# Fewer weight pieces in the forward rows, comparisons in four plain operations, and another order in the last phase

### Which function is being tuned?

```python
def _dtw_cost(D):                       # forward rows
    ...
            r = d_ij + jnp.minimum(jnp.minimum(up, left), diag)
...
def _backtrack(R, T1, T2):              # backward rows
    ...
        choice = jnp.argmin(jnp.stack([cd, cu, cl]))
...
def fp4_quant_dequant(x):               # blocks of 16
    scale = jnp.maximum(jnp.max(jnp.abs(xb), axis=-1, keepdims=True) / 6.0, 1e-12)
    idx = jnp.searchsorted(_MID, jnp.abs(xb / scale))
    return (_GRID[idx] * jnp.sign(xb / scale) * scale).reshape(shape)
...
x = x + _L0_xattn_ref(ctx_1024, _layernorm(x, axis=-1))
x = x + _L0_ffn_ref(_layernorm(x, axis=-1), w_gate, w_up, w_down)
```

### What was edited?

Forward chunks after the first held 16 - 5 weight pieces in their 8 rows; now each row holds one, between minimum and scan. The order of the weight pieces becomes an explicit list. Two small block-scale operations of each weight unit go from VectorE to GpSimd, and the reciprocal is done along with another piece. The comparisons become four operations after rows 3 to 6: ScalarE first writes the rows times `below` to `lowered`, two plain operations compare with it, one joins the codes, and one makes `gr`, which TensorE and ScalarE made in a pair of matmuls and an activation. The late code correction goes from ScalarE to GpSimd. The last two pairs of forward rows hand on no edge.

```diff
-CODE_ROWS = (1, 2, 3, 4, 5)
+CODE_ROWS = (3, 4, 5, 6)
+FILLED = (0, 2, 4, 6, 8, 10, 12, 14)
...
     if chunk < CHUNKS_:
-        return [p for p in range(2 * rows_of(chunk)) if p % 2 == 0 or not chunk or p // 2 not in CODE_ROWS]
+        return [p for p in FILLED if p < 2 * rows_of(chunk)]
...
+        if step == 0:
+            out, reached = over[:, 0:rows, ::-1], u[:, u0:u0 + rows, 1:1 + CW]
...
+                dve.wait_ge(rows_lowered, chunk + 1)
+                last = nc.vector.tensor_tensor(out, lowered[:, 0:rows, 0:CW], reached, ALU.is_ge)
...
+        elif step == 1:
+            out = above[:, h, 0:rows, CW + 1:1:-1]
...
+                last = nc.vector.tensor_tensor(out, lowered[:, 0:rows, 1:1 + CW], left, ALU.is_lt)
...
+            nc.vector.scalar_tensor_tensor(gr[:, chunk * CH + 1:chunk * CH + 1 + rows, :], above[:, h, 0:rows, 2:CW + 3],
+                                           1.0 / KCODE, above[:, h, 0:rows, 1:CW + 2],
+                                           ALU.add, ALU.subtract).then_inc(compared, 1)
...
+        def lower(chunk):
+
+            r0 = chunk % NCH * CH
+            act.wait_ge(row_done, (chunk + 1) * CH)
+            nc.scalar.activation(lowered[:, :, :], R[:, r0:r0 + CH, :], ACT.Identity,
+                                 scale=c["below"][:, 0:1]).then_inc(rows_lowered, 1)
...
                 fill.scalar(act, chunk, pair)
-                if pair == 0 and chunk > 1:
-                    keep_turns(chunk - 2)
-                if pair == 3 and chunk:
-                    for group in late_groups(chunk - 1):
-                        after(group)
...
+                if pair == 0 and chunk:
+                    lower(chunk - 1)
...
+    def gpsimd(self, pool, chunk):
...
+            nc.gpsimd.tensor_scalar(small["div"][:, 0:nb], small["max"][:, 0:nb], (1 + 2.0 ** -23) / 6.0, 1e-12,
+                                    ALU.mult, ALU.max).then_inc(self.bounded[n], 1)
+            nc.gpsimd.tensor_scalar(small["scale"][:, 0:nb], small["max"][:, 0:nb], -WS / 6.0, -WS * 1e-12,
+                                    ALU.mult, ALU.min).then_inc(self.bounded[n], 1)
```

In the last phase the first alignment waits for each part of its path by itself, a Silu activation runs ahead of its first use, some steps of the first two tiles change places, and the end is reordered:

```diff
+            if n == T - 1:
+                turn_h(n - 1)
             if inside(n, -2):
                 store(n - 2, b - (t < 2), (t - 2) % NT)
-            if inside(n, -1):
+            if inside(n, -1) and n < T - 1:
                 turn_h(n - 1)
...
         down(T - 3)
+        down(T - 2)
         turn_h(0)
-        down(T - 2)
         turn_h(1)
         down(T - 1)
```

More of the change, by code:

```diff
@@ L67, in constant_tiles @@
         level=sb("level", [PD, 1 + 2 * CW], F32), sense=sb("sense", [PD, 1], F32), place=sb("place", [PD, 1], F32), below=sb("below", [PD, 1], F32),
-        minus_ident=sb("minus_ident", [P, P], F16), code_plus=sb("code_plus", [PD, PD], F16),
-        code_minus=sb("code_minus", [PD, PD], F16), one=sb("one", [P, 1], F32),
+        minus_ident=sb("minus_ident", [P, P], F16), one=sb("one", [P, 1], F32),
         forced=sb("forced", [P, NT // 2, B], F32),
@@ L95, in make_constants @@
                     ("shift_on", 0.0), ("big_edge", 0.0), ("last_edge", 1.0), ("zero_edge", BIG),
-                    ("minus_ident", 0.0), ("code_plus", 0.0),
-                    ("code_minus", 0.0), ("one", 1.0), ("band", 0.0), ("swap", 0.0), ("gather", 1.0)):
+                    ("minus_ident", 0.0), ("one", 1.0), ("band", 0.0), ("swap", 0.0), ("gather", 1.0)):
         fill(c[name][:, :], v)
@@ L116, in make_constants @@
     between()
-    for name, value in (("minus_ident", -1.0), ("code_plus", KCODE), ("code_minus", -KCODE)):
+    for name, value in (("minus_ident", -1.0),):
         t = c[name]
@@ L527, in __init__ @@
         self.last = sb("last", [PD, 1 + CW])
+        self.lowered = sb("lowered", [PD, CH, 1 + CW])
         self.ended = es.enter_context(nc.semaphore("rings_ended"))
@@ L571, in rows_of @@
     return min(CH, ROWS - chunk * CH)
-def above_by(chunk):
-    return sum(-(-rows_of(c) // (CH // 2)) for c in range(chunk))
 def late_groups(chunk):
@@ L593, in sem @@
         return es.enter_context(nc.semaphore("f_" + name))
-    Dr, R, u, above = rings.Dr, rings.R, rings.u, rings.above
+    Dr, R, u, above, lowered = rings.Dr, rings.R, rings.u, rings.above, rings.lowered
     over = es.enter_context(nc.sbuf_tensor("f_over", [PD, CH, CW], F16))
[L597 to L600, removed]
+    min_done, row_done, shifted, placed, compared, codes_done, rows_lowered = (
+        sem(n) for n in ("min_done", "row_done", "shifted", "placed", "compared", "codes_done", "rows_lowered"))
     d_loaded = rings.loaded
@@ L614, in compare @@
     def compare(dve, chunk, step):
[L620 to L627, removed]
-                dve.wait_ge(codes_done, chunk)
[L630 to L641, removed]
+        rows, h = rows_of(chunk), chunk % 2
@@ new lines, in compare @@
+        r0, u0, ended = chunk % NCH * CH, chunk % 2 * CH, chunk == CHUNKS_ - 1
+        left, own = R[:, r0:r0 + rows, 0:CW], R[:, r0:r0 + rows, 1:1 + CW]
+        if chunk >= CHUNKS_ - 2:
+            dve.wait_ge(compared, 3 * chunk + min(step, 2))
+        if step == 0:
+            out, reached = over[:, 0:rows, ::-1], u[:, u0:u0 + rows, 1:1 + CW]
+            if ended:
+                dve.wait_ge(codes_done, chunk)
+                last = nc.vector.scalar_tensor_tensor(out, left, c["below"][:, 0:1], reached, ALU.mult, ALU.is_ge)
+            else:
+                dve.wait_ge(rows_lowered, chunk + 1)
+                last = nc.vector.tensor_tensor(out, lowered[:, 0:rows, 0:CW], reached, ALU.is_ge)
+            last.then_inc(compared, 1)
+        elif step == 1:
+            out = above[:, h, 0:rows, CW + 1:1:-1]
+            if ended:
+                last = nc.vector.scalar_tensor_tensor(out, own, c["below"][:, 0:1], left, ALU.mult, ALU.is_lt)
+            else:
+                last = nc.vector.tensor_tensor(out, lowered[:, 0:rows, 1:1 + CW], left, ALU.is_lt)
+            last.then_inc(compared, 1)
+        elif step == 2:
@@ L674, in _ @@
                 fill.vector(dve, chunk, 2 * q + 1)
-        for step in range(5):
+        for step in range(4):
             if CODE_ROWS[step] >= rows_of(CHUNKS_ - 1):
@@ L684, in _, with hold_below @@
     def _(pool):
-        path_room.clear(pool, gr)
+        def hold_below(group):
+            pool.wait_ge(codes_done, (SH + LAG * group + LAG - 1) // CH + 1)
+            cells = codes.cells(SH + LAG * group, LAG)
+            nc.gpsimd.tensor_scalar(cells, cells, late["keep"][:, group:group + 1], late["up"][:, group:group + 1],
+                                    ALU.mult, ALU.add).then_inc(codes_ready, 1)
+        path_room.clear(pool, gr)
+        for chunk in range(2 * CHUNKS_):
+            if 0 < chunk <= CHUNKS_:
+                for group in late_groups(chunk - 1):
+                    hold_below(group)
+            fill.gpsimd(pool, chunk)
     @block.tensor
     def _(pe):
[L689 to L700, removed]
         for chunk in range(CHUNKS_):
@@ L709, in _ @@
                                      R[:, r - 1:r + 1, CW], start=True, stop=True).then_inc(shifted, 1)
-                if pair >= 2 and chunk:
-                    turn(chunk - 1, pair - 2)
                 fill.tensor(pe, chunk, pair)
[L714 to L724, removed]
+        pe.wait_ge(placed, (ROWS - LAG) // 2 + 1)
     @block.scalar
@@ L746, in _ @@
                 s = chunk * CH + 2 * pair + 1
-                if s < ROWS:
+                if s < ROWS - LAG + 1:
                     act.wait_ge(shifted, s // 2 + 1)
@@ L820, in clear, with path @@
         for t, v in ((self.N[:, :, :], 0.0), (self.red[:, :], 0.0),
-                     (gr[:, 0, 0:1], 0.0), (gr[:, 0, 1:1 + CW], 1.0)):
+                     (gr[:, 0, 0:1], 0.0), (gr[:, 0, 1:1 + CW], 1.0 / KCODE)):
             self.nc.gpsimd.memset(t, v).then_inc(self.cleared, 1)
 CLEARED = 4
-def path(nc, es, block, edge, codes, gr, codes_ready, room, c, out_counts, fill, early, x, ctx_in, rings,
-         last_turns):
+def path(nc, es, block, edge, codes, gr, codes_ready, room, c, out_counts, fill, early, x, ctx_in, rings):
     def sem(name):
@@ L909, in sum_here @@
             dve.wait_ge(x_done, chunk + 1)
-            with nc.allow_low_precision(reason="whole numbers up to 2048"):
+            with nc.allow_low_precision(reason="whole numbers up to 2048, over KCODE"):
                 nc.vector.tensor_reduce(red[:, slot:slot + CH], X[:, chunk // NCH % 2, lo:lo + CH, :], AX.X,
@@ L914, in _ @@
         cross()
-        dve.wait_ge(codes_ready, CB)
+        dve.wait_ge(codes_ready, CB - 1)
         for done in range(skipped, SLOTS):
@@ L1057 @@
 FIRST_X = [f"x{k}" for k in range(WHOLE)]
-ORDERS = {0: ["z"] + FIRST_X + "g0 g1 m E Z X0 X1 X2 X3 X4 g2 X5 X6 X7".split(),
-          1: "h0 h1 h2 h3 h4 g0 g1 h5 h6 m h7 g2".split()}
+ORDERS = {0: ["z"] + FIRST_X[:5] + ["M"] + FIRST_X[5:] + "g0 g1 m E g2 Z X0 X1 X2 X3 X4".split(),
+          1: "h0 h1 h2 h3 h4 g0 x5 x6 x7 g1 h5 h6 m h7 g2".split()}
```

(162 more changed lines are left out.)

20 lines of the change are left out of this document (3 added, 17 removed).

### What did one profiled run look like?

One profiled execution on the slowest core, in us unless ns is written; L12 is line 12 of the kernel. 1 busy time (PEld: TensorE's weight loads), 2 busy tenths in 40 slices (PEclk: granted clock), 3 DMA queues, 4 the chain that ended last, 5 costly groups with the idle time before them and its releaser, 6 DMA issues. The chain is left out here.

```text
span 642.5 us, 9419 instructions; the slowest of 8 cores (641.1 to 642.5 us)
## 1 busy us (share of the span) xinstructions
PE 463.4 (72%) x2297; PEld 260.9 (41%) x2297; DVE 544.8 (85%) x2601; ACT 261.6 (41%) x807; POOL 90.6 (14%) x131
## 2 busy tenths in 40 slices
PE   3694577777777666755656566349899999999838
PEld 2341454554554444432323333214344444444413
DVE  5858999999999999979999999866768888876930
ACT  3554344444444555545565556302222312232111
POOL 6422000000000000000000000043352442021110
PEclk9988555555555555555555555579989999999959
DMA  8513232222222222411001100011131332123020
GB/s 253 141 63 99 47 49 46 34 47 48 33 48 33 47 31 47 94 63 30 24 24 30 33 14 2 25 58 33 34 62 33 71 87 56 40 66 75 0 62 33
DMA packets 92788, 33.94 MB, mean 53 GB/s; under 512 B 81232, under 2 KB 81744, under 8 KB 92736
## 3 DMA queue, kind: packets, MB, share of 16 engines
q1 hardware_dynamic: 92736, 33.35, 22.7%
HBM read 20.19 MB, written 6.26 MB: 41 GB/s over the span
## 5 line engine op out<-in xcount | busy, mean ns | idle before, releaser
L708 PE MATMUL edge<-f_R,shift_back 128*128 128x2 f32 x380 | 111.6, 363 | 71.6 <-DVE f_R L667 70.1
L708 PEld LDWEIGHTS edge<-f_R,shift_back 128*128 128x128 f32 x380 | 95.3, 311 | 117.5 <-DVE f_R L667 117.5
L1838 PE MATMUL m_gu<-wgu,m_xT 128*128 128x512 f16 (+1 forms) x576 | 118.8, 368 | 4.6 <-DVE m_h L1724 3.9
L750 ACT ACTIVATE f_u<-edge,big_edge 128x2 f32<-128x2 f32 x190 | 50.0, 263 | 116.5 <-PE edge L708 116.1
L929 DVE TENSOR_TENSOR_SCAN b_N<-codes,b_N 128x33 f16<-128x33 f16 x380 | 84.1, 221 | 3.5
L1838 PEld LDWEIGHTS m_gu<-wgu,m_xT 128*128 128x128 f16 x576 | 56.9, 99 | 65.3 <-DVE m_h L1724 5.7
L981 PE MATMUL edge<-b_N,shift_on 128*128 128x2 f16 x190 | 35.4, 187 | 53.3 <-DVE b_N L929 48.7
L1010 ACT ACTIVATE codes<-edge,last_edge 128x2 f16<-128x2 f32 x190 | 51.0, 269 | 55.3 <-PE edge L981 51.7
L667 DVE TENSOR_TENSOR_SCAN f_R<-f_u,f_Dr 128x17 f32<-128x17 f32 x380 | 69.9, 184 | 1.4
L659 DVE TENSOR_TENSOR f_u<-f_R 128x16 f32<-128x16 f32 x380 | 64.0, 168 | 2.0 <-PEq L204 1.3
L1509 POOL TENSOR_TENSOR m_pa<-columns,m_first 128x512 f32<-128x512 f32 x7 | 7.3, 1043 | 353.3 <-DVE m_path L1735 353.3
(11 more groups left out here) (220 smaller groups left out, 846.8 us busy)
## 6 DMA issues: line engine op xcount, KB each, us to landing
f_Dr<-table SPq DMA_DIRECT2D x192, 16.0 KB, 2.1
p_raw<-in_L_ffn_w_gate_dram SPq DMA_DIRECT2D x11, 256.0 KB, 2.9
p_raw<-in_L_ffn_w_up_dram SPq DMA_DIRECT2D x11, 256.0 KB, 3.0
d_xin<-in_x_dram SPq DMA_DIRECT2D x4, 512.0 KB, 7.1
d_cin<-in_ctx_dram SPq DMA_DIRECT2D x8, 256.0 KB, 9.8
table<-d_d SPq DMA_DIRECT2D x8, 256.0 KB, 2.4
p_raw<-in_L_ffn_w_down_dram SPq DMA_DIRECT2D x8, 256.0 KB, 2.7
m_craw<-in_ctx_dram SPq DMA_DIRECT2D x2, 1024.0 KB, 6.4
```

The costliest lines, as they stand in the source:

```text
L708: nc.tensor.matmul(edge[:, (s // 2) % 2, 0:2], c["shift_back"][:, :], R[:, r - 1:r + 1, CW], start=True, stop=True).then_inc(shifted, 1)
L750: nc.scalar.activation(u[:, at:at + 2, 0], edge[:, (s // 2) % 2, 0:2], ACT.Identity, bias=c["big_edge"][0:PD, 0:1]).then_inc(placed, 1)
L1838: last = nc.tensor.matmul(p_gu[side][(t + i) % 2][:, 0:k * P], xT[:, t % 2, a, kk, :], wgu[:, w, kk, o:o + k * P], start=(kk == 0 and a == ...
```

### What were the times without the change?

| what | value |
|---|---|
| median time | 644.52 us (644.47 to 644.57) |
| profiled execution, its own time | 644.29 us |
| its span, slowest core | 642.5 us (cores 641.1 to 642.5) |
| VectorE busy | 544.8 us (85%) |
| TensorE matmul busy | 463.4 us (72%) |
| ScalarE busy | 261.6 us (41%) |
| GpSimd busy | 90.6 us (14%) |
| VectorE busy, 100 to 290 us | 185.12 of 190 us, TensorE's granted clock 0.50 |
| VectorE busy, 300 to 385 us | 83.85 of 85 us |
| TensorE busy, 500 to 600 us | 100 of 100 us, granted clock 1.00 |

### What was predicted before the run?

VectorE was taken to set the pace before the last phase, with no idle time in the forward rows. Sum: 644.5 + 15 (forward) + 3 (backward) - 1 (crossing) - 15 (last phase) = 646 us; 643 named likeliest, range 629 to 653.

### Faster or slower?

Slower: a run takes 3.7% more time than it did.

| | before | changed |
|---|---|---|
| median time, us | 644.57 | 668.48 |
| ratio, 95% interval | | 1.037 (1.0359 to 1.0381) |
| profiled execution, its own time, us | 644.29 | 669.75 |
| its span on the slowest core, us | 642.5 | 668.0 |
| up to the first forward row, us | 63.2 | 64.5 |

The stages are read from the starts of VectorE's instructions. The changed kernel is 24 us slower: the forward rows lose 32.2 us, the backward rows 3.3 and the stage ahead of them 1.3, and the last phase gives 11 back.

A forecast was written before the change was run, and what follows sets the result against it.

The forecast's parts named there:

- the loss forecast for the forward rows: Forward rows: waiting for ScalarE's lowered rows outweighs a small saving; +12 to +18 us net over 46 chunks.
- the step from the sum of 646 to the 643 that was named: Whole kernel: terms sum to 646 us; 643 called likeliest, as bare gaps may hide part of the stall.
- the 0.4 to 0.5 us a chunk of the prediction: First comparison: stalls 0.2 to 0.3 us, about 0.4 more in six chunks of ten with a weight activation between.
- the saving in the forward rows: Forward rows: four bare gaps and one comparison less save about 0.15 us of a chunk's 4.5.
- The cost of a bare gap: Forward rows, scan to next minimum with nothing between: 0.22 to 0.24 us after a 0.18 us scan.
- The last phase: Last phase: -12 us from a transposing DMA no longer behind a store, -3 from earlier first alignment and ramp.
- The backward rows and the crossing: Backward rows take some 17 more pieces, +3 us; the crossing loses two matmuls, -1 us.
- The lean toward "no change": Whole kernel: 643 us named likeliest; within 2% 0.76, faster by over 2% 0.19, slower 0.05.
- The strongest opposite case in the prediction: Forward rows: the lowered rows arrive in time, forward saves 6 us, the time is 626 us; faster by over 2% 0.19.

### Why was the prediction wrong?

The prediction was 643 us with a range of 629 to 653; the time is 668.48. The direction was missed, and the loss forecast for the forward rows, 12 to 18 us, was half of what it is. Of the 25 us that were missed some 17 lie in the forward rows, 4 in the last phase, and 3 in the step from the sum of 646 to the 643 that was named.

**The main cause of the outcome was seen, and nearly sized.** The kernel is slower because in each of 46 chunks VectorE's first code comparison waits for a copy that ScalarE makes behind the edge of the chunk's first two rows and, in 17 chunks, behind weight activations. Its distance from scan to next minimum is 800 ns on average, where the comparison without a wait takes about 297 (an estimate; the three other code operations of a chunk took 276 to 301): 46 x 0.503 = 23.1 us, against the 18 to 23 us that follow from the 0.4 to 0.5 us a chunk of the prediction. With the copy taken out, and the comparisons multiplying themselves, the kernel took 650.54 us. With the same four operations one row later, when the copy has arrived, and the wait for the next chunk's distances ahead of the last of them, it took 645.08 us against 644.57 before. Of the 23.4 us between this run and the changed kernel some 20 are the wait for the copy, and about 3 the other wait.

That the wait's total came out right was in part luck. Without a weight activation the wait cost 0.34 us, not 0.2 to 0.3; activations stood in the way in 17 chunks of 46, not in six of ten; and in 9 of the 17 there were two of them, which cost 0.92 us. These errors nearly cancel.

**The step that failed is the saving in the forward rows.** The prediction let the forward rows save 6 us apart from the wait, and so put them at +12 to +18 us. They lost 32.2 us. Without the wait they are not 6 us shorter but 9 us longer: 32.2 - 23.1 = 9.1. With the operations one row later, where the wait is nearly gone, they took 224.5 us against 215.9 before. The gaps behind the scans did become cheaper: without the 23.1 us they sum to 99.7 us, against 106.0 before, which is the saving of 6 us. (The four gaps that became bare were counted rightly and named wrongly: three of them in a chunk lost a weight piece, and the fourth a comparison.) What was put at nothing, without a reason, is the other half of the row, from minimum to scan, which rose from 109.9 to 125.3 us. Three things make up about 15 of these 15.4 us; they are read from the distances of the trace, and no run changed them one by one:

- Before, 55 of 380 rows had only a small operation or nothing there, at 0.20 to 0.24 us; now 8 have, and the others hold a full piece of about 0.29. The prediction left these slots as they were. In fact 147 slots went, and only 51 of the 423 full pieces left the forward rows; the other 96 had held the small operations, which take 0.17 us, a reciprocal, or nothing. The 47 rows make about 47 x 0.08 = 4 us.
- The reciprocal is now in a row beside a full piece: 19 such rows took 13.6 us together, of which plain rows with a piece would have taken about 6.5 (13 x 0.30 + 6 x 0.44). The 7 us are about 0.27 us each, and some 2 us of waiting for GpSimd's small operations in three of them. Before, 22 reciprocals cost about 0.06 us more each than the piece whose slot they had.
- The first weight load came 2.3 us late for VectorE, and rows with a piece are 6 to 8 ns longer.

**The cost of a bare gap was right for most rows and wrong for one.** A bare gap is the distance from a scan to the next minimum with nothing between. The prediction took 0.22 to 0.24 us from a run of six scans; bare gaps after rows 1 and 2 took 0.219. After a chunk's last row one took 0.287 (0.290 before the change), since a wait for the next distances stands there with no instruction to hide it. Over 46 chunks that is 3.1 us; with the wait in front of a comparison the bare gaps fell by 3.8 us in all.

**The last phase was right in kind and too large.** The prediction had -15 us: 12 from issuing the transposing DMA of the last tile but one ahead of a store, and 3 from the ramp. The phase gave 11 us, and the kernel before with this part of the change alone took 633.35 us, 11.2 us under 644.57. From the last gate or up matmul to the end it became 10.7 us shorter, and up to there only 0.5: the first such matmul did start 2.8 us earlier, near the 3 of the prediction, but the lead was lost on the way. TensorE's granted clock was 0.50 over the phase's first 20 us, where it had been 0.57 and 0.77 in the two halves of that stretch before; whether that took the lead back, no run shows. At the end the 33 matmuls did start as soon as those of the tile before ended, at 643.61. What was missed: with them gone from behind the first transposes, TensorE waited 3.63 us for a ScalarE copy that stood in program order behind the rounding of the last part, and the next 12 matmuls ran at a mean granted clock of 0.60. With that copy moved forward the wait was 0.76 us, the 12 matmuls ran at 1.00, and the kernel took 664.7 to 665.9 us.

**The backward rows and the crossing.** The prediction had +3 and -1 us; measured +3.3 and -0.3. The weight work fills 15 more slots of the backward rows, near the 17 that the prediction had.

**The lean toward "no change" had no support.** The terms added up to 646 us, and 643 was named because bare gaps might hide part of the wait. A shorter row should do the opposite: VectorE comes to its comparison sooner, and the copy, tied to the edge of the first two rows, does not. The strongest opposite case in the prediction, a copy that arrives in time, could be ruled out from the trace of the kernel before: its ScalarE activation behind the edge began 1.02 us after the scan of row 1 and took 0.37 us, and the comparison was due 1.12 to 1.24 us after that scan. In the changed kernel the copy ended 1.42 us after it, or later.

**A rival that fell.** GpSimd now works during the forward rows, 68 operations, and could have slowed VectorE. The Trainium skill, "SBUF — State Buffer", section "SBUF: two separate sides", has a VectorE instruction with two SBUF inputs and a GpSimd instruction that reads SBUF exclude one another for the whole instruction. By that rule 80 further GpSimd operations of 0.38 us among the forward rows could cost up to some 30 us, as an estimate. With them the forward rows took 248.3 instead of 248.1 us and the kernel 669.06 instead of 668.48, so this trace does not agree, and the measurement decides. What overlap cost was small: a bare gap of 221 ns took 233, and one of 287 up to 372 where the code correction lay over it.

### What carries over to other kernels?

When work is handed to another engine so that the bounding engine's instruction gets cheaper, date its arrival from the trace: the event it stands behind in the helper's program order, plus the helper's other work at that place, against the moment the bounding engine gets there. Here a handover that saves 0.05 us per comparison cost 0.5 us per chunk, and one row more of distance removed nearly all of it. Where an engine runs a fixed pattern of slots, sum the distances between starts over all slots before and after, with the small operations and empty slots counted as what they are: "a slot less" is worth the average slot. And after each reordering at the end of a kernel, look at what the moved block had been hiding.

### What did the runs show of the hardware?

- A comparison on VectorE over 128 x 128 float32 took 268 to 292 ns as a plain two-input operation and 329 ns with a multiplication by a per-partition scalar; over 64 columns the latter took 261.
- A wait alone in front of a VectorE instruction that already waits for its predecessor is not free: 287 against 219 ns from scan to minimum, though VectorE's list of waits has none for that load. With the wait in front of a code operation, that one took no longer than elsewhere (303 against 301 ns).
- With 80 more GpSimd operations of 0.38 us among them, VectorE's forward rows took 248.3 us instead of 248.1.
- A TensorE wait of 3.63 us was followed by 12 matmuls in 4.44 us at a mean granted clock of 0.60; after a wait of 0.76 us the same 12 took 2.75 us.
